# Node slots by type moved into the gate edges' sort, scratch fills moved to ScalarE's DMA queue, and five result buffers instead of two

## The diff under test

Three parts. (1) The count of nodes by type (`typ` to `of_type`: 4 small VectorE operations, two matmuls, then some 24 more VectorE operations, and 25 indirect stores of node numbers to `nid_d`) leaves `dispatch` and `experts_by_tile` and stands in `sort_edges`: the VectorE part at batch 3 of its loop, the stores on GpSimd behind it. (2) The fills of scratch in DRAM in `sort_edges` are issued by ScalarE instead of GpSimd, in another order; the 4-byte stores of `spare` follow in the middle of the loop. (3) `combine` has a buffer for each of its five groups: groups 2 and 3 are loaded in `gate_scores`, which waits for them, and group 4 at the start of `combine`.

```diff
 def sort_edges(k):
...
             @block.gpsimd
             def _(g):
...
-                g.dma_start(k.xs_d.rearrange("(j p) f -> p j f", p=P), bc(bare[:, :].unsqueeze(1), (P, XT + 2, D + 2))
-                            ).then_inc(s_bared, 16)
-                g.wait_ge(s_bared, 16)
-                g.wait_ge(s_bare, 2)
-                g.dma_start(k.xs_d.rearrange("(j p) f -> p j f", p=P)[:, :, D:D + 1].bitcast(I32), spare[:, :].unsqueeze(2),
-                            allow_slow_non_contiguous=True).then_inc(s_bared, 16)
...
-                g.wait_ge(s_bared, 112)
+                g.iota(ids1[:, :], [[P, NT]], base=0, channel_multiplier=1).then_inc(s_ids, 1)
+                g.wait_ge(s_ids, 1)
+                g.wait_ge(s_trash, 16)
+                g.wait_ge(s_tslot, 1)
+                for t in range(NT):
+                    g.indirect_dma_start(k.nid_d, bass.IndirectOffsetOnAxis(tslot_i[:, t:t + 1], 0), ids1[:, t:t + 1], None,
+                                         bounds_check=(XT1 + 1) * P - 1, oob_is_err=True).then_inc(s_idd, 16)
+                g.wait_ge(s_idd, 16 * NT)
             @block.tensor
...
+                pe.wait_ge(s_const, 5)
+                pe.wait_ge(s_typ, 1)
+                rows = typ[:, :, :].rearrange("p t x -> p (t x)")
+                pe.matmul(pL[0][:, 0:NT * T1], before[:, :], rows, start=True, stop=True)
+                pe.matmul(pL[0][:, 128:128 + NT * T1], ones[:, :], rows, start=True, stop=True).then_inc(s_tcnt, 1)
             @block.scalar
             def _(a):
+                a.wait_ge(s_zero, 1)
+                a.wait_ge(s_bare, 3)
+                a.dma_start(k.nid_d.rearrange("(j p) f -> p j f", p=P), trash[:, :].unsqueeze(2),
+                            allow_slow_non_contiguous=True).then_inc(s_trash, 16)
+                a.dma_start(k.x_d[NP:].rearrange("(j p) f -> p j f", p=P), bc(zero[:, 0:D].unsqueeze(1), (P, XT1, D))
+                            ).then_inc(s_bared, 16)
+                a.dma_start(k.q_d[N:NP], zero[0:NP - N, 0:D]).then_inc(s_bared, 16)
+                for half in range(2):
+                    a.dma_start(k.kvr_d.rearrange("(n r) d -> n (r d)", r=8)[N:NP, half * 8 * D:(half + 1) * 8 * D],
+                                zero[0:NP - N, 0:8 * D]).then_inc(s_bared, 16)
+                a.dma_start(k.xs_d.rearrange("(j p) f -> p j f", p=P), bc(bare[:, :].unsqueeze(1), (P, XT + 2, D + 2))
+                            ).then_inc(s_xsd, 16)
                 a.wait_ge(s_begin, 1)
...
+                    if n == NB // 2:
+                        a.wait_ge(s_xsd, 16)
+                        a.dma_start(k.xs_d.rearrange("(j p) f -> p j f", p=P)[:, :, D:D + 1].bitcast(I32),
+                                    spare[:, :].unsqueeze(2), allow_slow_non_contiguous=True).then_inc(s_xsd, 16)
             @block.vector
...
                 turned_hot(0)
+                e.wait_ge(s_nt, 16)
+                done(e.tensor_scalar(real[:, :], k.pcol[:, :], float(N - (NT - 1) * P), None, ALU.is_lt))
+                done(e.tensor_copy(kind[:, :], ntype[:, :]))
+                done(e.tensor_tensor(typ[:, :, :], bc(k.iota[:, 0:T1].unsqueeze(1), (P, NT, T1)),
+                                     bc(kind[:, :].unsqueeze(2), (P, NT, T1)), ALU.is_equal))
+                done(e.tensor_scalar(typ[:, NT - 1, :], typ[:, NT - 1, :], real[:, 0:1], None, ALU.mult))
+                e.sem_inc(s_typ, 1)
...
+                def type_slots():
+                    done(e.tensor_scalar(tiles[:, :], k.iota[0:1, 0:32], float(P), None, ALU.mult))
+                    done(e.memset(tgoes[:, :, :], 1.0))
...
+                    done(e.tensor_copy(tslot_i[:, :], tplace[:, :]))
+                    e.sem_inc(s_tslot, 1)
...
+                    done(e.tensor_copy(k.of_type[:, :], tof_f[:, :]))
+                e.wait_ge(s_tcnt, 1)
+                done(e.tensor_copy(tin[:, :, :], pL[0][:, 0:NT * T1].rearrange("p (t x) -> p t x", x=T1)))
+                done(e.tensor_copy(ttot[:, :, :], pL[0][:, 128:128 + NT * T1].rearrange("p (t x) -> p x t", x=T1)))
                 for n in range(NB + 1):
+                    if n == 3:
+                        type_slots()
 def experts_by_tile(k, of_tile, w1, w2, ahead):
...
-                sp.wait_ge(s_ids, 16 * NT)
                 sp.dma_start(k.nid[:, :].unsqueeze(2), k.nid_d[0:XT1 * P].rearrange("(j p) f -> p j f", p=P),
...
                 edge = SCAT[2]
-                for t in range(NT):
-                    g.indirect_dma_start(k.nid_d, bass.IndirectOffsetOnAxis(tslot_i[:, t:t + 1], 0), ids1[:, t:t + 1], None,
-                                         bounds_check=(XT1 + 1) * P - 1, oob_is_err=True).then_inc(s_ids, 16)
                 for j in range(XT):
 def gate_scores(k, gs, gd, agg, score, yrest):
...
+                for g in (2, 3):
+                    fetch_y(k, sp, yrest[:, g - 2, :, :], g, s_yin)
+                sp.wait_ge(s_yin, 32)
 def combine(k, ybuf, yrest, gate, to):
...
             full = to[0:(NT - 1) * P, :].rearrange("(t p) d -> p t d", p=P)
+            fetch_y(k, sp, yrest[:, 2, :, :], 4, s_yin)
             for g in range(NT // GROUP):
                 t = g * GROUP
                 sp.wait_ge(s_x[g], GROUP * E)
-                if g + 2 < NT // GROUP:
-                    fetch_y(k, sp, ybuf, g + 2, s_yin[g + 2])
```

More of the change, by code:

```diff
@@ L165, in graph_tables @@
     k.npcol = k.sb(ctx, "npcol", [P, 1])
+    k.of_type = k.sb(ctx, "of_type", [1, 32], I32)
 def structure(k, wqkv):
@@ L397, in sort_edges @@
         trash = k.sb(c, "trash", [P, XT1 + 1], I32)
+        ntype = k.sb(c, "ntype", [P, NT], I32)
+        ids1 = k.sb(c, "ids1", [P, NT], I32)
+        tslot_i = k.sb(c, "tslot_i", [P, NT], I32)
+        kind = k.sb(c, "kind", [P, NT])
+        real = k.sb(c, "real", [P, 1])
+        typ = k.sb(c, "typ", [P, NT, T1])
+        tin = k.sb(c, "tin", [P, NT, T1])
+        ttot = k.sb(c, "ttot", [P, T1, NT])
+        tgoes = k.sb(c, "tgoes", [P, T1, NT])
+        tupto = k.sb(c, "tupto", [P, T1, NT])
+        tfull_i = k.sb(c, "tfull_i", [P, T1], I32)
+        tfull = k.sb(c, "tfull", [P, T1])
+        tbase = k.sb(c, "tbase", [P, T1])
+        tslot = k.sb(c, "tslot", [P, NT, T1])
+        tplace = k.sb(c, "tplace", [P, NT])
+        tspare = k.sb(c, "tspare", [P, 1])
+        tiles = k.sb(c, "tiles", [1, 32])
+        tlater = k.sb(c, "tlater", [1, T1 - 1, 32])
+        tof_f = k.sb(c, "tof_f", [1, 32])
         pT = [k.ps(c, f"pT{i}") for i in range(2)]
@@ L408, in sort_edges @@
         s_row = [k.sem(f"row_in{b}") for b in range(2)]
-        s_bare, s_bared = k.sem("bare_ready"), k.sem("bare_stored")
+        s_bare, s_bared, s_xsd = k.sem("bare_ready"), k.sem("bare_stored"), k.sem("rows_bared")
+        s_nt, s_typ, s_tcnt, s_tslot, s_trash, s_ids, s_idd = [k.sem(x) for x in
+            ("types_in", "types_chosen", "types_counted", "type_slots", "trash_stored", "ids_ready", "ids_put")]
         with k.block() as block:
@@ L415, in _ @@
                 sp.dma_start(k.gpair[:, :, :], io["gpair"]).then_inc(s_in, 16)
+                sp.dma_start(ntype[:, :], io["ntype_t"]).then_inc(s_nt, 16)
                 sp.wait_ge(s_low, 1)
@@ L439, in _ @@
                 g.memset(bare[:, :], 0.0).then_inc(s_bare, 1)
-                g.wait_ge(s_bare, 1)
                 g.iota(spare[:, :], [[P, XT + 2]], base=2 * NP, channel_multiplier=1).then_inc(s_bare, 1)
                 g.iota(trash[:, :], [[P, XT1 + 1]], base=NP, channel_multiplier=1).then_inc(s_bare, 1)
-                g.dma_start(k.xs_d.rearrange("(j p) f -> p j f", p=P), bc(bare[:, :].unsqueeze(1), (P, XT + 2, D + 2))
-                            ).then_inc(s_bared, 16)
-                g.wait_ge(s_bared, 16)
-                g.wait_ge(s_bare, 2)
-                g.dma_start(k.xs_d.rearrange("(j p) f -> p j f", p=P)[:, :, D:D + 1].bitcast(I32), spare[:, :].unsqueeze(2),
-                            allow_slow_non_contiguous=True).then_inc(s_bared, 16)
[L449 to L458, removed]
-                g.wait_ge(s_bared, 112)
+                g.iota(ids1[:, :], [[P, NT]], base=0, channel_multiplier=1).then_inc(s_ids, 1)
[6 more added lines that the diff above has]
+                g.wait_ge(s_idd, 16 * NT)
             @block.tensor
@@ L539, in _ @@
                                      ).then_inc(s_same, 1)
+                    if n == NB // 2:
+                        a.wait_ge(s_xsd, 16)
+                        a.dma_start(k.xs_d.rearrange("(j p) f -> p j f", p=P)[:, :, D:D + 1].bitcast(I32),
+                                    spare[:, :].unsqueeze(2), allow_slow_non_contiguous=True).then_inc(s_xsd, 16)
+                a.wait_ge(s_xsd, 32)
+                a.wait_ge(s_bared, 64)
             @block.vector
@@ L543, in _ @@
                 done = Chain(e, s_v)
+                flat = lambda a: a[:, :, :].rearrange("p x t -> p (x t)")
                 e.wait_ge(s_in, 32)
@@ L607, in places @@
```

(91 more changed lines are left out.)

## The computation

```python
def _typed_matmul(x, W, node_type):                    # layer 1: needs the nodes sorted by type
    all_t = jnp.einsum('ni,tio->tno', x, W)
    return all_t[node_type, jnp.arange(x.shape[0])]
...
alpha = ee / (denom[dst] + 1e-16)                      # layer 1's gates: needs edges sorted by dst
agg = jax.ops.segment_sum(h[src] * alpha[:, :, None], dst, num_segments=M).reshape(M, -1) + b_gat
scores = _layernorm(agg, ln_gamma, ln_beta).reshape(M, HEADS, NUM_EXPERTS).mean(1)
...
for ei in range(NUM_EXPERTS):
    g = jnp.where(topk_i == ei, w, 0.0).sum(-1)
    hh = jax.nn.gelu(x @ W1[ei] + b1[ei], approximate=False)
    out = out + g[..., None] * (hh @ W2[ei] + b2[ei])
```

## The kernel as it stood

| | |
|---|---|
| median of 3 runs | 3147.08 us (3146.26 to 3157.28) |
| the profiled execution, its own time | 3149.64 us |
| its span in the trace | 3147.9 us |
| mean granted TensorE clock | 0.861 |
| busy: PE / DVE / ACT / POOL | 71% / 60% / 39% / 56% |

### One profiled run, no edit

The page is one execution under the profiler, slowest core; times in us unless marked ns, Lnnn a source line. Parts: engine busy times, 40 slices in busy tenths (PEclk is TensorE's granted clock), DMA queues, the critical chain, the costliest instruction groups (busy, mean ns, idle before and its releaser), DMA issues. The chain is left out here.

```text
span 3147.9 us, 40883 instructions
## 1 busy us (share of the span) xinstructions
PE 2244.2 (71%) x11566; PEld 1728.8 (55%) x11566; DVE 1899.5 (60%) x3798; ACT 1230.6 (39%) x3169; POOL 1767.2 (56%) x1702
## 2 busy tenths in 40 slices
PE   1597788888876217886599488887887979999100
PEld 0464566666654204554355266666665779999100
DVE  7753899999987302222455399999997631111536
ACT  0241566656553103332255355565653023333002
POOL 1026777777746564554233477777773037777232
PEclk9999888898987559998799798989898969999655
DMA  4624878888841222113577877887782023222213
GB/s 163 163 88 136 254 238 252 242 256 250 253 123 57 98 63 84 51 49 93 208 311 303 282 243 236 254 244 242 243 243 78 1 52 74 51 55 45 78 44 141
DMA packets 233371, 498.86 MB, mean 158 GB/s; under 512 B 60049, under 2 KB 115023, under 8 KB 228790
## 3 DMA queue, kind: packets, MB, share of 16 engines
q0 software_dynamic: 104528, 327.58, 33.6%
q1 hardware_dynamic: 126892, 166.68, 17.1%
q10 hardware_dynamic: 1744, 2.11, 0.2%
HBM read 374.01 MB, written 122.19 MB: 158 GB/s over the span
## 5 line engine op out<-in xcount | busy, mean ns | idle before, releaser
L884 POOL DMA_INDIRECT kv<-kvr_d,step_rel x440 | 473.5, 1076 | 152.6 <-issue 132.0
L884 POOL DMA_INDIRECT kv<-kv_d,step_src x440 | 474.8, 1079 | 145.8 <-issue 145.2
L993 PE MATMUL pm<-kv,pick 128*128 128x264 f32 (+1 forms) x1760 | 522.2, 447 | 4.9 <-issue 3.2
L980 PE MATMUL pq<-acc,hot 128*128 x1760 | 449.3, 401 | 50.0 <-ACT hot L915 38.8
L993 PEld LDWEIGHTS pm<-kv,pick 128*128 128x128 f32 x1760 | 363.1, 217 | 92.1 <-issue 20.8
L980 PEld LDWEIGHTS pq<-acc,hot 128*128 128x128 f32 x1760 | 350.3, 203 | 113.4 <-issue 59.2
L1050 DVE TENSOR_TENSOR prod<-pq,kv 128x1024 f32<-128x1024 f32 x220 | 268.6, 1221 | 78.5 <-issue 26.2
L2477 POOL DMA_INDIRECT rs<-gs_d,pair x256 | 259.9, 1015 | 83.8 <-issue 83.8
L1068 DVE TENSOR_TENSOR kv<-kv 128x512 f32<-128x512 f32 x440 | 283.2, 685 | 15.1 <-ACT kv L962 14.4
L922 ACT ACTIVATE gap<-iota,step_neg 128x128 f32<-128x128 f32 x880 | 278.4, 390 | 0.0
L1059 DVE TENSOR_REDUCE cs<-prod 128x32 f32<-128x1024 f32 (+1 forms) x220 | 266.8, 1213 | 0.3
(11 more groups left out here) (489 smaller groups left out, 4009.1 us busy)
## 6 DMA issues: line engine op xcount, KB each, us to landing
loc<-loc_d SPq DMA_DIRECT2D x220, 256.0 KB, 4.8
y_d<-y SPq DMA_DIRECT2D x100, 128.0 KB
ybuf<-y_d SPq DMA_DIRECT2D x5, 2560.0 KB, 9.8
tab<-tab_d SPq DMA_DIRECT2D x336, 32.2 KB
row<-low_d SPq DMA_DIRECT2D x32, 256.0 KB, 3.3
w<-in_W SPq DMA_DIRECT2D x2, 4096.0 KB
xs_d<-bare POOLq DMA_DIRECT2D x1, 7482.0 KB, 32.3
xs<-xs_d SPq DMA_DIRECT2D x56, 129.0 KB, 2.1
```

The source lines that it names most:

```text
L884: g.indirect_dma_start(kv[:, s % (RG * Q), 0:2 * D], None, kv_d, bass.IndirectOffsetOnAxis(idx_all[:, s:s + 1], 0), bounds_check=last_row, ...
L980: ins = pe.matmul(pq[n % 2][:, r * D:(r + 1) * D], hot[:, n % 2, r * P:(r + 1) * P], flat[:, W0:][:, bass.ds(node[0][n % 4 * 2 + r // 2], ...
L993: ins = pe.matmul(pm[n % 3][:, 0:W], pick[:, m % 2, 2 * i + r, :], kv[:, s, D:D + W], start=(r == 0), stop=(r == 1))
```

## On the chip

Run time stayed within half a per cent, down by 0.32%.

| | before | changed |
|---|---|---|
| median | 3150.2 us (3141.78 to 3157.28, 13 runs) | 3140.1 us (3136.72 to 3155.58, 13 runs) |
| ratio | | 0.9968, 95% interval 0.9956 to 0.9981 |
| profiled execution, span | 3147.9 us | 3135.0 us |
| mean granted TensorE clock | 0.861 | 0.860 |

What follows compares the result with a forecast made beforehand. Three places, each bound by something else: VectorE in the combine, GpSimd's queue at the experts' start, a sort loop with little slack on any engine. -9 - 13 + 2 = -20 us gave 3127 us, range 3115 to 3140.

Steps and rivals of the forecast that it cites:

- The combine, -9 us forecast: Combine, where VectorE sets the end: both waits go (19.7 us), less stretched additions and a later gate stage; net -9 us.
- both waits of VectorE: Combine: VectorE's waits for a group of results, 9.85 and 9.89 us, both go with five buffers, 19.7 us.
- GpSimd's eight additions: Combine: beside VectorE's work they stretch it about 2.6 us each, some 7 us more than now for all eight.
- the gate stage: Before the combine: it must wait for 5 MB, partly overlapped, and ends about 4 us later.
- The experts, -13 us forecast: Experts' start: without 25 node-number scatters in GpSimd's queue tile 4 is in time, where TensorE waits 15.65 us; net -13 us.
- Tile 5: Experts' start: the 3 MB of weights loaded ahead still hold it back; no separate size given.
- The VectorE work taken out of the dispatch: Dispatch: it ran under GpSimd's scatters and was free there.
- The sort, +2 us forecast: Sort: added small operations +7 us, earlier fills -8 us, 4-byte stores about 3 us; net +2 us.
- the small VectorE operations (+7): Sort: about 5 us of small operations plus some 2 us of operations and matmuls ahead of the loop count in full.
- the fills (-8): Sort: the fills come earlier, so the row load that waited 7.98 us behind them no longer waits; -8 us.
- the 4-byte stores of `spare` (+3): Sort, in mid-loop: they should hold up rows by about 3 us, 13 us long before.
- The rival named in the prediction: Sort: fills and 4-byte pieces hold ScalarE 20 us, experts stay held by weights; about 3165 us, chance of slower 0.05.

## Afterwards

### Why the prediction was wrong

The prediction was -20 us (3127 us, range 3115 to 3140); the median came out at 3140.1 us, 10 us below the 3150.2 us of before timed beside it. Its three terms were -9 for the combine, -13 for the experts and +2 for the sort.

**The combine, -9 us forecast, -9.4 us in the traces.** It was said that with five buffers both waits of VectorE for a group of results go (19.7 us), that GpSimd's eight additions stretch VectorE's work by 2.6 us each, and that the gate stage ends 4 us later, since it waits for 5 MB. VectorE's 60 operations took 29.23 and 15.91 us without a wait, 45.1 us. From its first operation to the end the stage fell from 65.0 to 51.9 us, and the gate stage grew by 3.7 us. The kernel before with this part alone took 3139.67 us, ratio 0.9967 (0.9951 to 0.9983). This step was right, and it is as large as the whole net gain.

**The experts, -13 us forecast, -23.9 us in the traces.** The direction and half of the mechanism were right: the first result's scatter waited behind 25 stores of node numbers in GpSimd's queue, and tile 4 came late behind it (TensorE waited 15.65 us before, 1.99 us after). Tile 5 was held up all the same, as forecast (4.22 us before, 4.38 us after). From the first result to the sixth the stage fell from 46.7 to 32.9 us, 13.8 us, about the term. The term missed what lies ahead of the first result, which came 28.9 us after the stage's start before and 18.8 us after it now, because it took the stores as innocent of the transfers beside them. With the stores the row buffers of the first tiles landed 14.9 us after their issue, and 4.5 us without. The kernel before with nothing moved, only the entries of the table of node numbers put 64 bytes apart instead of 4, had its first result after 20.6 us. It took 3134.56 us in all, ratio 0.9954 (0.9933 to 0.9975), and reached its sixth tile 64.7 us after the stage's start instead of 75.6, and without the stores in this stage it was 51.7: 10.9 us for the addresses, 13.0 us for the queue. With the 25 stores alone put back into this stage it took 72.9 us, so 21 of the 23.9 us are shown to be theirs. The other 3 stay open; two traces of the same expert code differ by 1 (75.6 and 74.5 us). The VectorE work taken out of the dispatch was free there, as forecast: from the last scatter of the dispatch to the experts' start both kernels have 7.7 us.

**The sort, +2 us forecast, +26.9 us in the traces. This is the step that failed.** The sum had the small VectorE operations (+7), the fills (-8) and the 4-byte stores of `spare` (+3) in it, and put the 25 stores of node numbers at nothing, without a reason. The sort's loop takes a fresh row of 256 KB from DRAM in every turn of 2.3 us, two buffers deep, and these loads were what slowed: VectorE waited 32.8 us for them, 8.0 before. Beside the stores a row landed 9.4 us after its issue (median, in the changed kernel with the fills back on GpSimd), and 3.4 us beside the same stores with their entries 64 bytes apart. With the stores taken back to the experts the sort's end came 26.4 us earlier, at 210.9 us, which is 0.6 us later than before: the rest of the term, +2 us, was about right, but in part by luck. In the parts that were summed, the slots took 5.4 us of VectorE in one stretch (125.83 to 131.22), the operations ahead of the loop 1.7 us, the wait of 7.98 us behind the fills went, and the stores of `spare` cost 6.9 us of waits instead of the 3 forecast. That makes +6 us. Two things outside the sum took 5.5 us back: VectorE reached its first row 2.1 us earlier (111.0 against 113.0 us), and its waits for TensorE in the loop fell from 21.2 to 17.8 us. Moving the fills, by itself, brought nothing: with them back on GpSimd the sort ended at 237.1 us, against 237.3, where the sum had -5 us for it (-8 and +3).

**The rival named in the prediction, that ScalarE is held by issuing the fills and slows the sort, did not come.** ScalarE's issues took 27 us (63.2 to 90.4), 21 of them at the small store to `q_d`, but ScalarE's first operation of the loop starts at 115.9 us (117.3 before). The changed kernel with the fills back on GpSimd took 3140.18 us and ended the sort at 237.1 us, against 237.3. The Trainium skill says in "DMA: Bandwidth & Descriptors", section "Issuing engines are not separate DMA queues", that transfers run on the same DMA engines whichever engine started them, and that only issue time is saved. These two runs agree.

**The main cause of the small gain** is thus that the 25 stores of node numbers were moved from one stage whose transfers pace it into another whose transfers pace it, and cost about the same in both (26.4 us in the sort; 21 us in the experts, by the kernel that has them there with all else of the change). That they cost so much is in their addresses. A store of 128 nodes writes 128 numbers of 4 bytes, and nodes of one type get consecutive slots. With the slots 64 bytes apart, the changed kernel took 3117.7 us, ratio 0.9899 (0.9868 to 0.9930); in a table just as dense but with neighbouring slots 928 bytes apart, it took 3111.88 us, ratio 0.9881 (0.9852 to 0.9910). Both (4 runs each, with intervals that overlap) end the sort at 213.8 us instead of 237.3. In the second table slots 16 apart are neighbours, so one store still writes pairs; it is the long runs, about 32 numbers of one type at a time, that are gone. The Trainium skill says in "DMA: Bandwidth & Descriptors", section "Specifications", that below 512 bytes a transfer is done as a read-modify-write. That fits writers of neighbouring numbers waiting for each other, but the runs show only that runs of neighbours are slow, not how; and pieces just as small are nearly free when apart (213.8 us against 210.9 us with none).

The -2.6 us between the sort and the experts and the -3.8 us between the sixth tile and the gate stage are not larger than what traces of the same code differ by. Two kernels that are as before there, one with the combine's part alone and one with only the table's entries spaced, differ from it by +1.0 and -4.1 us in the first stretch and by +3.8 and +0.2 us in the second. What stays open is at what distance between 4 and 64 bytes, and at what length of a run of neighbours, the cost goes.

### What to carry to other kernels

Before moving a transfer to where its issuing engine is idle, look at what else is in flight there and whether a loop is paced by it; price the transfer by what lands late beside it (here 14.9 us against 4.5 us for the same loads), not by its bytes or its engine's time. Scatter small pieces so that one store doesn't write long runs of neighbours in DRAM: a permuted or padded table costs a few small operations and took 22 to 28 us off the changed kernel, more than the whole change gave. And time the parts of a compound change one by one: one part alone had the whole net gain, while the others cancelled out.

### What the runs showed of the hardware

- 25 indirect stores, 12.8 KB in all, of 4-byte pieces to neighbouring addresses, issued over 32 us, slowed the loads beside them: a loop that loads 256 KB in each 2.3 us took 23.5 us longer, and 129 KB loads landed in 14.9 us instead of 4.5 us. In the experts the stores themselves landed 4.0 to 24.4 us after their issue. The same pieces 64 or 928 bytes apart cost 2.9 us together with all else that differs (213.8 against 210.9 us). The 8-byte stores of the edges, whose places are spread over 262 KB, landed in 2.1 us in the experts' steady stretch.
- GpSimd's own view doesn't show it: each store takes 0.98 us there, dense or spaced.
- One ScalarE issue of a 75 KB store behind 3.6 MB of fills and the fill of the dense table took 21.09 us, against 0.29 to 0.56 us for each issue of SyncE ahead of the loop, and 0.59 us for the same store on GpSimd's queue before. It took 22.56 us with the 25 stores back in the experts, and 13.13 and 10.58 us with the spaced and the permuted table; why was not traced.

  ```profile
  66.92 21.09 ACTq L552 DMA_DIRECT2D q_d<-zero  x1
  ```
- GpSimd's additions of 128x1280 stretch VectorE's work beside them almost by their own length: 20 operations took 29.23 us beside eight of them, and 8.01 us alone, 2.65 us more for each addition of 2.9 us.
